# Latent cross attention of a two-layer decoder rebuilt on 64-row products, two heads side by side

**Profiler page.** The page is one execution under the profiler, slowest core; times in us unless marked ns, Lnnn a source line. Parts: engine busy times, 40 slices in busy tenths (PEclk is TensorE's granted clock), DMA queues, the critical chain, the costliest instruction groups (busy, mean ns, idle before and its releaser), DMA issues.

```text
span 351.1 us, 6536 instructions; the slowest of 8 cores (348.4 to 351.1 us)
## 1 busy us (share of the span) xinstructions
PE 332.1 (95%) x2418; PEld 250.9 (71%) x2418; DVE 243.0 (69%) x518; ACT 194.5 (55%) x373; POOL 170.0 (48%) x143
## 2 busy tenths in 40 slices
PE   6999999999999989998899999998999999999994
PEld 2665566555567888798787898876677777866993
DVE  3867687766722699778698988746677777724555
ACT  3584586545540167264189999466556665533320
POOL 2145867999695565210055412370455666662201
PEclk9899999999999999999999999999999999999998
DMA  7987001110010500000344100022022211200000
GB/s 184 263 245 273 22 19 25 30 30 20 22 33 23 208 33 3 2 0 17 77 90 121 37 22 2 1 51 50 17 52 49 51 43 41 52 3 0 3 0 15
DMA packets 18839, 19.55 MB, mean 56 GB/s; under 512 B 7851, under 2 KB 15480, under 8 KB 18296
## 3 DMA queue, kind: packets, MB, share of 16 engines
q1 hardware_dynamic: 18664, 19.01, 19.9%
q10 hardware_dynamic: 144, 0.13, 0.1%
HBM read 12.64 MB, written 1.18 MB: 39 GB/s over the span
## 4 chain that ended last, share of the span: by engine, by line
PE 76%; DVE 10%; DMA 4%; ACT 3%; POOL 3%; issue 3%; SPq 1%; DVEq 0%; POOLq 0%; ACTq 0%
PE ps L565 71%; POOL arena L427 2%; PE ps L1011 2%; PE ps L682 2%; DVE res L1761 2%; DMA arena<-wkA_dram 1%; PE ps L588 1%; DMA arena_r<-k_scratch 1%; DMA k_scratch<-arena 1%; DVE stats L1468 1%; DVE arena_r L1532 1%; ACT arena L1276 1%; ACT att_w L1357 1%; DVE veps L1476 1%; DVE mv L1471 1%
## 5 line engine op out<-in xcount | busy, mean ns | idle before, releaser
L565 PE MATMUL ps<-arena_r 64*128 64x512 f32 (+4 forms) x608 | 106.6, 368 | 3.1 <-DVE v_b L1663 0.6
L565 PEld LDWEIGHTS ps<-arena_r 64*128 64x128 f32 (+2 forms) x608 | 71.0, 185 | 26.4 <-issue 11.9
L1276 ACT ACTIVATE arena<-ps 128x1024 f32<-128x1024 f32 (+1 forms) x56 | 53.8, 964 | 39.0 <-PE ps L565 36.4
L427 POOL TENSOR_TENSOR arena<-arena 128x1024 f32<-128x1024 f32 x23 | 54.7, 2378 | 15.8 <-ACT arena L1276 13.6
L565 PE MATMUL ps<-wD_h,wqB_h 128*128 128x384 f32 (+1 forms) x240 | 54.3, 340 | 0.0
L1555 DVE TENSOR_REDUCE minus_max<-ps 128x1 f32<-128x512 f32 x64 | 39.3, 682 | 19.5 <-PE ps L565 19.4
L565 PE MATMUL ps<-arena 128*64 128x512 f32 (+2 forms) x288 | 50.3, 483 | 0.0
L1422 ACT ACTIVATE arena<-ps,negm 128x512 f32<-128x512 f32 x64 | 43.0, 715 | 1.4 <-DVE negm L1830 1.3
L565 PEld LDWEIGHTS ps<-wD_h,wqB_h 128*128 128x128 f32 (+1 forms) x240 | 41.5, 191 | 3.1 <-issue 0.2
L1830 DVE TENSOR_REDUCE negm<-ps 128x1 f32<-128x512 f32 x64 | 39.8, 681 | 4.2 <-PE ps L565 4.2
L565 PE MATMUL ps<-keyh,att_w 128*128 128x256 f32 (+2 forms) x128 | 34.4, 334 | 2.2 <-ACT att_w L1357 1.4
(11 more groups left out here) (218 smaller groups left out, 578.0 us busy)
## 6 DMA issues: line engine op xcount, KB each, us to landing
arena_r<-arena_r SPq DMA_DIRECT2D x16, 148.0 KB, 2.3
gate_up<-gate_up_dram SPq DMA_DIRECT2D x1, 2304.0 KB, 12.7
over_all<-over_sum SPq DMA_DIRECT2D x56, 32.0 KB, 1.9
downF<-downF_dram SPq DMA_DIRECT2D x1, 1152.0 KB, 15.0
arena_r<-q_scratch SPq DMA_DIRECT2D x4, 256.0 KB
arena_r<-k_scratch SPq DMA_DIRECT2D x8, 128.0 KB
arena_r<-arena_r SPq DMA_DIRECT2D x16, 64.0 KB, 2.1
arena<-wvA_dram SPq DMA_DIRECT2D x2, 256.0 KB, 5.9
```

What stands on the lines that cost most here:

```text
L427: nc.gpsimd.tensor_tensor(acc[p % 2], first, pt[(TT * p + k) % SLOTS], ALU.add).then_inc(s["padd"], 1)
L565: return pe.matmul(out, lhsT, rhs, start=start, stop=stop, skip_group_check=True)
L1276: nc.scalar.activation(pt[i % SLOTS][0:n, 0:2 * width].rearrange("p (hh t) -> p hh t", hh=2), ps[0:n, bank:bank + 2, 0:width], ACT.Exp, sc ...
```

**Old kernel.**

| | before |
|---|---|
| median of 3 runs (range) | 353.03 us (352.41 to 353.40) |
| the profiled execution | 353.01 us |
| its span, slowest core (core 4) | 351.1 us; the other cores 348.4 to 349.9 |
| PE busy | 332.1 us, 95% |
| DVE, ACT, POOL busy | 243.0, 194.5, 170.0 us |
| chain that ended last | PE 76%, DVE 10%, DMA 4%, ACT 3%, POOL 3% |

**Reference program.**

```python
def _L1_xattn_ref(x, latents, Wq, Wkv, Wo, ln1_w, ln1_b, ln2_w, ln2_b):   # x: context, latents: tokens
    xn, ln = _layernorm(x, ln1_w, ln1_b), _layernorm(latents, ln2_w, ln2_b)
    q = ln @ Wq
    kv = jnp.concatenate([xn, ln], axis=-2) @ Wkv
    k, v = jnp.split(kv, 2, axis=-1)
    q, k, v = (heads(q), heads(k), heads(v))          # 16 heads of 64
    logits = jnp.einsum('bhld,bhsd->bhls', q * scale, k * scale)
    w = jax.nn.softmax(logits, axis=-1)
    out = jnp.einsum('bhls,bhsd->bhld', w, v)
    return out.transpose(0, 2, 1, 3).reshape(B, L, INNER) @ Wo
```

**Patch.** Stage E gets the layout of stage A: one tile each for high keys, low keys, high queries and low queries, with one head on rows 0 to 63 and the other on 64 to 127, three buffers of each, and a separate row of ones (`lift_row`) and of maxima. The doubled operands and their DMAs are gone. A score takes four 64-row products for each head and tile, with the two heads side by side in the array; the maxima are taken of high x high alone, both heads at once, into banks 6, 7 and 2, 3. The context keys become step 0; the second step goes to banks 4 and 5. On PE the work of a pair is grouped by array shape. The sums and the normalisation of a pair come one or two pairs later. The split takes one instruction for both heads on each engine. The 16 idle matmuls become six of another shape.

```diff
-        def operands(kw, qw):
-            tiles = parts(arena_r, *([kw, kw, qw, qw] * 4))
-            return [[[tiles[8 * buf + 4 * hh + i] for hh in range(2)] for buf in range(2)] for i in range(4)]
...
+        rows_E = parts(arena_r[:, 4 * HID:RW], *[KPAD, KPAD, OT, OT] * 3, OT, OT, P)
+        HL = {stage: [[r[4 * b + i] for b in range(3)] for i in range(4)] for stage, r in (("A", rows_A), ("E", rows_E))}
+        max_rows_of, lift_row = {"A": rows_A[12:14], "E": rows_E[12:14]}, {"A": rows_A[14], "E": rows_E[14]}
...
-        STEPS = {"A": [[k] for k in range(TT)], "E": [[0, 1], [2, 3], [4]]}
+        STEPS = {"A": [[k] for k in range(TT)], "E": [[4], [0, 1], [2, 3]]}
...
             if stage == "E":
-                return 0
+                return (6 if p == PAIRS - 1 else 4) if step == 1 else 0
...
+        KEY_PARTS = [slice(0, MAX_W), slice(KEYS - MAX_W, KEYS)]
+        MAX_TILE_BANKS = [(6, 7), (2, 3)]
...
-                    sp.dma_start(k1[other_half[hh]].bitcast(F32), k1[own_half[hh]].bitcast(F32)).then_inc(s[f"k_dup{hh}"], 16)
...
-                    sp.dma_start(Q2[p % 2][hh][r].bitcast(F32), Q1[p % 2][hh][r].bitcast(F32)).then_inc(s["q_dup"], 16)
...
-                pool.wait_ge(s["prob"], i + 2)
+                pool.wait_ge(s["prob"], i + 3)
...
+                        if p >= 2:
+                            pe.wait_ge(s["prob"], n_steps * (p - 2) + 2)
                         mm3(ps[:, 4, 512 - K_FIRST:512], w, cols(x_keys, slice(0, K_FIRST)))
...
+                def max_tile(p, q):
+
+                    if q == 0:
+                        pe.wait_ge(s["k_hi"], p + 1)
                         pe.wait_ge(s["q_hi"], p + 1)
+                        if p == 0:
+                            pe.wait_ge(s["v_act"], 4)
+                        else:
+                            pe.wait_ge(s["mrow"], p)
+                        if p >= 2:
+                            pe.wait_ge(s["z"], p - 1)
+                        if p >= 3:
+                            pe.wait_ge(s["recip"], p - 2)
+
+                    free = n_max * p + 2 * q
                     if free >= 1:
                         pe.wait_ge(s["negmax"], free)
-                    mm(ps[:, 6, 0:MAX_W], query, K1[p % 2][hh][:, 0:MAX_W])
-                    ins = mm(ps[:, 7, 0:MAX_W], query, K1[p % 2][hh][:, KEYS - MAX_W:KEYS])
+                    for part, keys in enumerate(KEY_PARTS):
+                        for hh, r in enumerate(own_half):
+                            ins = mm(ps[:, MAX_TILE_BANKS[hh][part], 0:MAX_W], QH[p % 3][r, tok[q]], KH[p % 3][r, keys])
                     ins.then_inc(s["max"], 1)
...
-                        for hh in range(2):
-                            mm(out[hh], K1[p % 2][hh][:, key[k]], Q1[p % 2][hh], stop=False)
...
-                            ins = mm(out[hh], K2[p % 2][hh][:, key[k]], Q2[p % 2][hh], start=False)
+                        out = [ps[0:rows[k], bank + hh, queries * j:queries * j + queries] for hh in range(2)]
+                        for n, (x, y) in enumerate(((KH, QH), (KH, QL), (KL, QH))):
+                            for hh, r in enumerate(own_half):
+                                mm(out[hh], x[b][r, key[k]], y[b][r, :], start=n == 0, stop=False)
+                        if step == 0:
+                            pe.wait_ge(s["mrow"], p + 1)
+                        for hh, r in enumerate(own_half):
+                            ins = mm(out[hh], lift[r, 0:rows[k]], max_row[p % 2][r, :], start=False)
...
                     for g in range(5):
                         value(g)
                     max_tile(0, 0)
                     value(5)
-                    max_tile(0, 1)
                     project_k(1)
                     project_q(1)
-                    max_tile(0, 2)
-                    value(6)
-                    value(7)
-                    max_tile(0, 3)
-                    value(8)
+                    max_tile(0, 1)
+                    for g in range(6, 9):
+                        value(g)
+                    max_rows(0)
                     value(9)
-                    max_rows(0)
...
                     elif ahead:
-                        if p >= 1:
-                            weigh(p - 1, 2)
                         score(p, 0)
                         max_tile(p + 1, 0)
+                        score(p, 1)
+                        score(p, 2)
+                        max_tile(p + 1, 1)
+                        if more:
+                            project_k(p + 2)
+                            project_q(p + 2)
+                        else:
+                            for c in range(4):
+                                project_chunk(c)
+                        if p >= 2:
+                            over_rows(p - 2)
+                        max_rows(p + 1)
                         if p >= 1:
                             total(p - 1)
...
+                        for step in range(n_steps):
+                            weigh(p, step)
                     else:
...
+                        for step in range(n_steps):
+                            score(p, step)
+                        over_rows(p - 2)
+                        project_chunk(4)
                         total(p - 1)
...
+                        total_last(0)
+                        total_last(1)
+                        total_last(2)
+                        for step in range(n_steps):
+                            weigh(p, step)
                         project_chunk(5)
...
                         over_rows(p - 1)
...
+                        over_rows(p)
+                        project_chunk(6)
+                        project_chunk(7)
...
-            for _ in range(8):
-                for r, bank in ((slice(0, DH), 4), (slice(DH, P), 5)):
-                    mm(ps[:, bank, 0:2 * P], split_w["wqB"][0][r, :], split_w["wD"][0][r, 0:2 * P])
+            stay_warm(6, 4)
             attention("E")
...
-                        prob(p, 0)
                         if p >= 1:
                             keep_z(p - 1)
-                        prob(p, 1)
+                        for step in range(n_steps):
+                            prob(p, step)
+                        if more:
+                            k_hi(p + 2)
+                            q_hi(p + 2)
+                        if ahead:
+                            max_rows(p + 1)
                         for e in {2: [0], 3: [1], 4: [2], 5: [3], 6: [4, 5]}.get(p, []):
                             gate_up_hi(e)
...
+                    for hh, (bank, _) in enumerate(MAX_TILE_BANKS):
+                        v.tensor_reduce(minus_max[:, q, DH * hh:DH * hh + 1], ps[:, bank:bank + 2, 0:MAX_W], mybir.AxisListType.XY, ALU.max,
+                                        negate=True).then_inc(s["negmax"], 1)
...
+                        for q in range(OTT if ahead else 0):
+                            max_tile(p + 1, q)
+                        if p >= 2:
+                            normalise(p - 2)
+                        if more:
+                            shared_lo(p + 2)
                         if p >= 1:
                             reciprocal(p - 1)
```

More of the change, by code:

```diff
@@ L739, in weigh @@
                         pe.wait_ge(s["z"], p)
+                    if step == 0 and stage == "E":
+                        pe.wait_ge(s["negmax"], n_max * min(p + 2, PAIRS))
                     width = queries * len(steps[step])
@@ L787, in total_last @@
                             at = width * hh + queries * j + P * q
-                            ins = mm(ps[32 * block:32 * block + 32, 6, tok[group]], ones[0:rows[k], 0:32], src[0:rows[k], at:at + P],
-                                     start=k == first and group == 0, stop=k == nk - 1)
+                            ins = mm(ps[32 * block:32 * block + 32, sum_bank(stage, last), tok[group]], ones[0:rows[k], 0:32], src[0:rows[k], at:at + P],
+                                     start=k == first and group == 0, stop=k == steps[-1][-1])
                     if step == n_steps - 1:
@@ L1598, in attention @@
                 else:
-                    q_lo(0)
-                    k_lo(0, 0)
+                    shared_lo(0)
                     max_tile(0, 0)
-                    k_lo(0, 1)
-                    for i in range(1, n_max):
-                        max_tile(0, i)
-                    max_rows(0)
-                    k_lo(1, 0)
-                    q_lo(1)
+                    max_tile(0, 1)
+                    shared_lo(1)
                 for p in range(PAIRS):
@@ L1645, in attention @@
                         apply_norm("ctx", context, cz[:].rearrange("p (o d) -> p o d", o=1), [slice(0, 1)], CTX)
+                if stage == "E":
+                    reciprocal(PAIRS - 1)
+                    normalise(PAIRS - 2)
+                    normalise(PAIRS - 1)
+                    return
                 for step in (reciprocal, normalise):
```

258 lines of the change are left out of this document (70 added, 188 removed).

**Forecast.** PE's queue was taken to bound the kernel. Savings of 10.7 us in seven pairs, 0.8 before the first score and 1.1 in the last pair, 12.6 off 353.0, gave 340.4, forecast as 340.5, range 338.5 to 346.

**After the run.** The kernel now needs 2.7% less time.

| | before | after |
|---|---|---|
| median of 4 runs (range) | 352.84 us (352.41 to 353.40) | 343.29 us (342.33 to 344.21) |
| ratio, 95% interval | | 0.973 (0.970 to 0.976) |
| profiled execution, its span | 353.01, 351.1 | 343.68, 341.9 |
| PE busy | 332.1 us, 95% | 323.4 us, 95% |
| DVE, ACT, POOL busy | 243.0, 194.5, 170.0 us | 229.1, 187.1, 165.9 us |

The changed kernel is 9.5 us faster. The forecast was 340.5 in a range of 338.5 to 346.0: inside the range, 2.8 us over the point. It lies in the part of the range (342.5 to 346) that the forecast gave to rivals A and D, with a chance of 0.20, and not in its own part. A few executions of some kernels were slow, with cores of one die at a lower granted clock; all medians and ratios here leave them out.

A forecast was written before the change was run, and what follows sets the result against it.

The forecast's parts named there:

- A: Rival: four tight places in a pair missed by 0.05 to 0.15 each, DVE and ACT set pace; 344.5, shared chance 0.20.
- D: Rival: in the 77-column form the heads run one by one, costing 3.8 us; 344.3, within the shared chance 0.20.
- Point (1): Scores: two 128-row matmuls become four 64-row ones, two at a time; 20 slots of 0.118 before and after, no gain.
- (2): Maxima on PE: eight slots a pair become four, 4 x 0.137 = 0.55 us saved.
- (3): Array-shape visits on PE: fewer in each pair, 0.20 + 0.15 = 0.35 us saved.
- (4): PE's two waits for DVE in a pair go, 0.45 us saved, if no new ones come.
- Point (5): The 16 key and 16 query DMAs on SP go; worth nothing in the steady state.
- No new waits: Waits in the new pair: four places within 0.1 us, max_tile 0 slack 0.05; a miss costs lateness plus 0.1 restart.
- point (6): DVE and ACT drop each split's second instruction and the second maxima copy; off the path.
- some 0.5 early: Slack of the reciprocal, last on DVE's queue, for which the next pair's max_tile 0 waits.
- B: Rival: 64-row slots stretch to 0.157 because each needs two weight loads; 7.5 us more, 347.9, chance 0.05.
- C: Rival: 64-row slots do not overlap at all; 22.7 us lost against 12.6 won, 363, chance 0.05 including partial forms.

The follow-up runs named there:

- e5: Changed kernel with every maxima matmul issued twice in a row to the same output: 348.74 us, 0.987 of the kernel before.
- e3: Changed kernel with the context step's values weighed ahead of max_rows, so two more array-shape visits a pair: 346.04 us, 0.980 of the kernel before.
- e10: Kernel before the change, with each maxima reduction reading half its columns: 350.61 us, 0.991 of the kernel before.
- e1: Changed kernel with only the keep_z wait left ahead of a pair's first maxima matmuls, the others taken earlier or dropped: 342.25 us, 0.971 of before.
- e9: Changed kernel with both heads' score products read from rows 0 to 63, so none can pair: 360.74 us, 1.021 of the kernel before.
- e6: Changed kernel with the high/low split again in two 64-row instructions each on ACT and DVE: 358.10 us, 1.015 of the kernel before.
- e8: Changed kernel with the context keys as second step of a pair instead of first: 346.97 us, 0.982 of the kernel before.
- e2: Changed kernel with one head's three score products written ahead of the other's in each tile: 343.88 us, 0.974 of the kernel before.

**Why the prediction was right and wrong.**

**The account of one pair.** 9.12 - 0.54 (maxima, e5) - 0.30 (visits, e3) - 0.43 (waits for DVE, e10) = 7.85, where the forecast took 7.75 and its sum from below gave 7.85 too. Measured are 8.20. The 0.35 between them are the joint ahead of max_tile 0: 0.31 of gap and 0.07 in the slot behind it, of which e1 takes back 0.29. So of the 0.45 by which a steady pair missed 7.75, 0.1 is in the savings, counted as 1.35 where 1.27 is measured, and the rest is the joint.

**Right.** That PE's queue sets the pace of a pair, before and after. Point (1): a pair of 64-row products costs 0.118, as one 128-row product; sixteen in a row show it, and e9 that it is two at a time. Points (2), (3) and (4): each measured by itself, within 0.05. Point (5): the DMAs bring nothing. max_tile 1 and `max_rows` hold. The forecast drew the slot of 0.118 and the entry of 0.20 from one row, 1.42 = 8 x 0.118 + 2 x 0.137 + 0.20, which can't tell the two apart; the changed kernel's sixteen slots in 1.89 give the first, and e3 puts a visit nearer to 0.15. The stretch before the first score, 0.65 against 0.8, and the last pair, 1.0 against 1.1, inside their bounds. DVE's busy time fell by 13.3 us over the seven pairs, 1.9 a pair (1.6 forecast), with no gain of its own.

**Wrong: the step "No new waits".** The place was named, max_tile 0, with a slack of 0.05; the price was "the lateness and the restart of 0.1". What failed is the price: it counted the late wait alone and not the semaphore instructions behind it on PE's queue, two more of 0.105 each, so that a wait which ends just in time already stops PE, and the restart comes on top. It was missed in pairs 1 to 6, with 0.38 instead of nothing (0.28 in pair 1, where two such instructions stand and not three). Over the seven pairs: pairs 2 to 5 were 0.45 longer each (1.8), pair 1 8.04 for 7.7, pair 6 8.94 for 8.35, pair 0 7.37 for 7.4; together 2.7, and with 0.15 and 0.1 at the ends the 2.95 by which the three stretches saved less than 12.6.

**Wrong: point (6), "off the path".** True of the time that it gives, not of what it holds up. By e6 the new order needs the merged split, since the reciprocal comes last on DVE's queue. A part that brings nothing when added can be one that the rest can't do without; the forecast's own "some 0.5 early" held the figure for it, against 1.2 us of doubled split on DVE and 1.0 on ACT ahead of it (0.65 and 0.37 in e6). In the same way "context first" was costed at nothing and holds 0.26 a pair (e8).

**The rivals.** A and D had the nearest times, 344.5 and 344.3, and A the right sort of cause, a tight place missed; but one of the four was missed and not all, and what it cost was PE's own queue, not the pace of DVE or ACT. That the measured time lies within A's part of the range is therefore in part luck. The Trainium skill, "TensorEngine Tiling (Array Packing)", section "PSUM Bottleneck", on which A was weighed, says that after a speedup by tiling the copies out of PSUM may become the bottleneck. It is in so far borne out as the late instruction is such a copy, but e1 leaves that copy where it is and gets 0.29 of the 0.38 back. B falls: the slots don't stretch, 0.118. C has its price of a slot confirmed (e9) and its premise refuted. D falls: the context's products stand in pairs 3 ns apart.

**Left open.** The second slot of maxima takes 0.21 to 0.24 instead of 0.137, in e1 as well: 0.1 a pair. It isn't the change of form, since pair 0 has that too and a slot of 0.139; it comes where PE has waited, and it is of the size of the restart of 0.1 that the forecast read from the earlier trace rows. No run takes the wait away altogether, so what causes it isn't isolated.

**What to carry to other kernels.**

Where several waits stand ahead of one instruction, ask which of them comes last, let that one be the last or only one there, and move the others to a place that PE passes while it has work in flight, or drop them where another wait implies them: a wait long satisfied still costs 0.105 us when it is queued behind a late one. Price a reordering by visits of an array shape (0.15 each here) as well as by products. And when a merged or moved instruction is costed at nothing, look what stands last on that engine's queue and who waits for it: the slack spent there can be worth more than the change.

**What the runs showed of the hardware that was not expected.**

- Semaphore instructions on PE's queue were carried out one after the other, 0.105 us apart at the joint ahead of max_tile 0, satisfied or not. A wait that sits on the weight load itself costs less (in e1 the load at 267.416, 0.05 after the copy's end, the matmul 0.002 later), but the second slot behind it is still 0.10 longer than in pair 0, where nothing is late.
- Two row halves fill up together although three products of one half are written before the other's (e2), and a stagger of 0.037 us between them, which follows the gap, does no harm: the slot stays 0.118.
- Two 64-row tiles give the full factor of 2: with both heads on one half (e9) the score products start one by one, 0.118 to 0.12 us apart, and with one head on each half two start in 0.118. The whole visit agrees: 5.43 instead of 3.55 us, and with the 0.38 of the joint, which is covered there, that is (1.88 + 0.38)/20 = 0.113 more for each slot. The Trainium skill, "TensorE: Matmul & The Clock Gate", section "Part 3: Packing small matmuls — row/col tiling", has 3.07 of 4 for four 32-row tiles; no loss of that kind is seen with two here.
- In e6 PE stood idle for 1.96 us on core 1, and the granted clock was 0.55 to 0.63 over the visit that followed. It fell so on seven of eight cores, behind this or a later wait of 1.9 us; each fall made stage E some 1.45 us longer. In the kernel before and in the changed one the longest wait of PE in stage E is 0.55 and 0.76 us on the slowest core, and the clock stays at 1.00 there.
